# Two attention layers over a graph on eight cores: the value bias added by GpSimd, one output group of four tiles, another order of tiles between the layers

### What is the reference?

```python
# layer 0, per graph; keys in 8 chunks of 128, a softmax over each chunk of its own
q, k, v = heads(x @ Wq.T + bq), heads(x @ Wk.T + bk), heads(x @ Wv.T + bv)
scores = clip(q @ k.T / sqrt(32), -10, 10); scores[adj == 0] = -10
ctx = sum over the 8 chunks j of softmax(scores[:, j]) @ v[j]
out = layernorm(ctx @ Wo.T + bo + x) * gamma + beta
x = layernorm(x + out)
# layer 1
q, k, v = heads(x @ wq.T + bq), heads(x @ wk.T + bk), heads(x @ wv.T + bv)
scores = q @ k.T / sqrt(32); scores[adj == 0] = -inf
x = layernorm(x + softmax(scores) @ v @ wo.T + bo)
```

### What does the change do?

GROUPS goes from (0, 2), (2, 4), (4, 6), (6, 7), (7, 8) to (0, 4), (4, 6), (6, 7), (7, 8). BO and its fold on VectorE go; GpSimd multiplies the value bias by 8 and adds it to the summed contexts of blocks 0, 1 and 2, and for tile 7 TensorE adds it by one more product. VectorE, in place of GpSimd, folds the step next to last, and makes the bias masks of tiles 0 and 1 one at a time. The statistics of tiles 4 and 5 come ahead of those of tiles 6 and 7, and T1.1 and K1.1 ahead of T1.2 and K1.2. In layer 1 ScalarE copies unit 2 ahead of the exp of unit 4.

```diff
-GROUPS = ((0, 2), (2, 4), (4, 6), (6, 7), (7, 8))
+GROUPS = ((0, 4), (4, 6), (6, 7), (7, 8))
...
-     ("V0.1", 6, "act"), ("Q0.1", 6, "act"), ("BO", 6, "dve")]
+     ("V0.1", 6, "act"), ("Q0.1", 6, "act")]
     + [("O0.0", 6, "act"), ("O0.1", 4, "dve"), ("O0.2", 0, "dve"), ("T1.0", 6, "act"), ("O0.3", 3, "dve"), ("K1.0", 1, "act"),
        ("Q1.0", 2, "act"), ("V1.0", 5, "dve")]
-    + [("Q1.1", 6, "act"), ("T1.2", 4, "act"), ("T1.1", 7, "act"), ("K1.2", 4, "act"), ("K1.1", 7, "act"), ("Q1.2", 7, "act"),
+    + [("T1.1", 7, "act"), ("Q1.1", 6, "act"), ("K1.1", 7, "act"), ("T1.2", 4, "act"), ("K1.2", 4, "act"), ("Q1.2", 7, "act"),
...
         turns(2 * p - 2)
         turns(2 * p - 1)
         for g, (_, end) in enumerate(GROUPS):
-            if p == 2 * end + 1 and g < 3:
+            if p == 2 * end + 1 and g < 2:
                 slots.append((f"R{g}", "act"))
             if p == 2 * end + 3:
                 slots.append((f"O{g}", "dve"))
-    slots.append(("R3", "act"))
+    slots.append(("R2", "act"))
     turns(UNITS - 2)
     turns(UNITS - 1)
-    return slots + [("O3", "dve"), ("R4", "act"), ("O4", "dve")]
+    return slots + [("O2", "dve"), ("R3", "act"), ("O3", "dve")]
...
-        NORM_ORDER = [0, 1, 2, 4, 6, 5, 7, 3] + [2 * PARTS + g for g in range(len(GROUPS))]
+        NORM_ORDER = [0, 1, 2, 4, 6, 3, 5, 7] + [2 * PARTS + g for g in range(len(GROUPS))]
...
-            def fold_bias():
-                bank_free("BO")
-                pe.wait_ge(c_loaded, DMA)
-                pe.matmul(bank_of("BO")[:, 0:P], c_in[:, C_V:C_V + P], w_t["O0"], start=True, stop=True).then_inc(filled, 1)
...
                 for t in range(t1 - t0):
                     if part == 0:
                         pe.wait_ge(l0_added, added_by(FIRST[1] - 1))
+                        pe.wait_ge(values_biased, 2)
                     else:
+                        pe.wait_ge(values_biased, 3)
                         pe.wait_ge(l0_folded, 1)
                         pe.wait_ge(l0_clipped, 2 * STEPS - 2)
...
                 if part == 2:
+                    pe.wait_ge(values_biased, 4)
                     pe.wait_ge(l0_folded, 3)
                     mm = pe.matmul(target, context[2][:, 0:P], w_t["O0"], start=False, stop=True)
                 else:
-                    pe.wait_ge(l0_folded, 4)
+                    pe.wait_ge(values_biased, 1)
+                    pe.matmul(target, c_in[:, C_V:C_V + P], w_t["O0"], start=False, stop=False)
+                    pe.wait_ge(pair_folded, 1)
                     for k in range(2):
...
-                if s == 7:
-                    pe.wait_ge(l0_logged, s)
-                    fill("BO")
-                    fold_bias()
...
             half_scores()
+            pe.wait_ge(l0_logged, STEPS)
+            fill("T1.1")
+            turn_x1(1)
             fill("Q1.1")
             project1("Q1.1")
+            taken_from("T1.1")
+            fill("K1.1")
+            project1("K1.1")
             pe.wait_ge(l0_scaled, STEPS + 1)
             fill("T1.2")
             turn_x1(2)
-            pe.wait_ge(l0_logged, STEPS)
-            fill("T1.1")
-            turn_x1(1)
             taken_from("T1.2")
             fill("K1.2")
             project1("K1.2")
-            taken_from("T1.1")
-            fill("K1.1")
-            project1("K1.1")
             other_half_scores()
             score1(2)
             fill("Q1.2")
...
                 turn(2 * p - 2)
                 turn(2 * p - 1)
                 for g, (_, end) in enumerate(GROUPS):
-                    if p == 2 * end + 1 and g < 3:
+                    if p == 2 * end + 1 and g < 2:
                         turn_inverse(g)
                     if p == 2 * end + 3:
                         project_out1(g)
                 mix1((p - 3) // 2, (p - 3) % 2)
             mix1(T - 2, 1)
-            turn_inverse(3)
+            turn_inverse(2)
             turn(UNITS - 2)
             turn(UNITS - 1)
-            project_out1(3)
-            turn_inverse(4)
+            project_out1(2)
+            turn_inverse(3)
             mix1(T - 1, 0)
             mix1(T - 1, 1)
-            project_out1(4)
+            project_out1(3)
 
...
-            def fold_bias():
-                dve.wait_ge(c_loaded, DMA)
-                dve.wait_ge(filled, filled_by("BO"))
-                dve.scalar_tensor_tensor(out=row_of(BO0), in0=bank_of("BO")[:, 0:P], scalar=float(T), in1=row_of(BO0),
-                                         op0=ALU.mult, op1=ALU.add).then_inc(taken["dve"], 1)
-
             def make_first_clip_masks():
                 dve.wait_ge(first_adj_loaded, DMA)
                 dve.tensor_scalar(clip_mask[:, 0:N].rearrange("p (t q) -> p t q", t=2), adj_int[:, :, :], 0.0, 0.5,
...
                 dve.tensor_scalar(clip_mask[:, at:at + cols], clip_mask[:, at:at + cols], 0.0, 0.5, ALU.is_equal, ALU.subtract)\
                    .then_inc(clip_made, 1)
 
-            def make_bias_masks(t0, t1):
+            def make_bias_mask(t):
                 dve.wait_ge(adj_loaded, DMA)
-                dve.tensor_scalar(bias_mask[:, t0:t1, :], bias_mask[:, t0:t1, :], 0.0, MASKED, ALU.is_equal, ALU.mult)\
-                   .then_inc(bias_made, 1)
+                dve.tensor_scalar(bias_mask[:, t, :], bias_mask[:, t, :], 0.0, MASKED, ALU.is_equal, ALU.mult)\
+                   .then_inc(first_bias_made, 1)
+
+            def fold_pair():
+
+                sums = scaled[:, (STEPS - 2) % SCALED, :]
+                dve.wait_ge(l0_scaled, STEPS - 1)
+                dve.tensor_tensor(sums[:, 0:2 * P], sums[:, 0:2 * P], sums[:, 2 * P:4 * P], ALU.add).then_inc(pair_folded, 1)
...
-                    if s == 8:
-                        fold_bias()
...
                 if s == 16:
-                    make_bias_masks(0, 2)
+                    fold_pair()
+                    make_bias_mask(0)
             last_stats(2)
             off_mean(2)
+            make_bias_mask(1)
             affine(2)
             last_stats(3)
             off_mean(3)
+            second_stats(1)
             second_stats(2)
             affine(3)
             second_stats(3)
-            second_stats(1)
             normalise0(2)
             normalise0(3)
...
+            add_residual1(1)
+            invert(3)
+            group_stats(1)
+            norm_context(2)
+            copy_turned(UNITS - 2, 0)
+            copy_turned(UNITS - 1, 0)
             add_residual1(2)
-            invert(4)
             group_stats(2)
             norm_context(3)
-            copy_turned(UNITS - 2, 0)
-            copy_turned(UNITS - 1, 0)
-            add_residual1(3)
+            normalise1(2)
             group_stats(3)
-            norm_context(4)
             normalise1(3)
-            group_stats(4)
-            normalise1(4)
...
             deviation(6)
             take_keys1("K1.0")
             take_queries1("Q1.0")
+            deviation(3)
             deviation(5)
             deviation(7)
-            deviation(3)
+            take_turned_x1(1)
             take_queries1("Q1.1")
+            take_keys1("K1.1")
             take_turned_x1(2)
-            take_turned_x1(1)
             take_keys1("K1.2")
-            take_keys1("K1.1")
-            for u in range(5):
+            for u in range(4):
                 exp1(u)
                 if u == 1:
                     take_queries1("Q1.2")
...
                         copy_turned(1, c)
             for c in range(2):
                 copy_turned(2, c)
+            exp1(4)
             exp1(5)
             for p in range(3, PAIRS):
                 for c in range(2):
...
                 exp1(2 * p)
                 exp1(2 * p + 1)
                 for g, (_, end) in enumerate(GROUPS):
-                    if p == 2 * end + 1 and g < 3:
+                    if p == 2 * end + 1 and g < 2:
                         take_inverse(g)
                     if p == 2 * end + 5:
                         deviation(2 * PARTS + g)
+            take_inverse(2)
+            deviation(2 * PARTS + 1)
+            copy_turned(UNITS - 2, 1)
+            copy_turned(UNITS - 1, 1)
             take_inverse(3)
             deviation(2 * PARTS + 2)
-            copy_turned(UNITS - 2, 1)
-            copy_turned(UNITS - 1, 1)
-            take_inverse(4)
             deviation(2 * PARTS + 3)
-            deviation(2 * PARTS + 4)
...
+            def scale_value_bias():
+                values = c_in[:, C_V:C_V + P]
+                pool.tensor_tensor(values, values, times[:, 0:1].to_broadcast([P, P]), ALU.mult).then_inc(values_biased, 1)
+
+            def bias_values(b, cols):
+
+                pool.wait_ge(l0_scaled, FIRST[b] + 1)
+                if b == 0:
+                    pool.wait_ge(l0_added, added_by(FIRST[1] - 1))
+                pool.wait_ge(values_biased, 1)
+                pool.tensor_tensor(context[b][:, 0:cols], context[b][:, 0:cols], c_in[:, C_V:C_V + 1].to_broadcast([P, cols]),
```

(63 more changed lines are left out.)

### What did one profiled run look like?

One profiled execution on the slowest core, in us unless ns is written; L12 is line 12 of the kernel. 1 busy time (PEld: TensorE's weight loads), 2 busy tenths in 40 slices (PEclk: granted clock), 3 DMA queues, 4 the chain that ended last, 5 costly groups with the idle time before them and its releaser, 6 DMA issues.

```text
span 149.2 us, 4198 instructions; the slowest of 8 cores (148.7 to 149.3 us)
## 1 busy us (share of the span) xinstructions
PE 139.5 (94%) x1664; PEld 81.5 (55%) x1664; DVE 125.4 (84%) x243; ACT 117.9 (79%) x209; POOL 71.0 (48%) x63
## 2 busy tenths in 40 slices
PE   7889999998999988999899799999999999999990
PEld 2342242223345645677338467867776677777880
DVE  0288998989899999988969599979897998979952
ACT  3047999988899898986649998888699887998731
POOL 7800025585357999495899990891031000311210
PEclk9999999999999999999999999999999999999999
DMA  4999999599950000000202100000000100010011
GB/s 111 185 175 162 162 232 155 52 136 136 155 93 4 0 4 0 4 2 4 68 2 51 22 4 0 4 0 2 0 4 0 40 0 4 0 42 0 0 40 35
DMA packets 8467, 7.80 MB, mean 52 GB/s; under 512 B 2432, under 2 KB 6656, under 8 KB 8448
## 3 DMA queue, kind: packets, MB, share of 16 engines
q0 software_dynamic: 4976, 3.93, 21.2%
q1 hardware_dynamic: 3472, 3.61, 9.8%
HBM read 10.42 MB, written 0.52 MB: 73 GB/s over the span
## 4 chain that ended last, share of the span: by engine, by line
PE 61%; DVE 12%; ACT 11%; DMA 7%; issue 7%; POOL 0%; DVEq 0%; ACTq 0%; POOLq 0%
PE psum L539 18%; PE psum L559 9%; PE psum L521 9%; DMA clip_mask<-adj_t 7%; PE psum L459 7%; PE psum L478 6%; PE psum L444 5%; DVE stage L739 4%; ACT stage L1031 3%; ACT ring L999 2%; DVE stats L764 2%; ACT inverse L1009 2%; ACT inverse L1005 2%; PE psum L584 2%; DVE scaled L752 1%
## 5 line engine op out<-in xcount | busy, mean ns | idle before, releaser
L739 DVE SCALAR_TENSOR_TENSOR stage<-psum,clip_mask 128x1024 f32<-128x1024 f32 x32 | 37.6, 1214 | 3.0 <-DVE clip_mask L724 1.4
L1031 ACT ACTIVATE stage<-stage,row_max 128x1024 f32<-128x1024 f32 x32 | 36.5, 1147 | 2.1 <-DVE row_max L827 2.1
L837 DVE CUSTOM_DVE_ANT_0 stage<-psum,bias_mask 128x1024 f32<-128x1024 f32 x28 | 33.1, 1221 | 4.3 <-issue 4.1
L999 ACT ACTIVATE ring<-stage 128x1024 f32<-128x1024 f32 x32 | 33.5, 1052 | 3.2 <-DVE stage L739 3.2
L539 PEld LDWEIGHTS psum<-ident,stage 128*128 128x128 f32 x256 | 27.5, 141 | 13.1 <-ACT stage L1031 7.5
L539 PE MATMUL psum<-ident,stage 128*128 128x128 f32 x256 | 32.8, 279 | 0.7 <-ACT ring L1041 0.5
L1155 POOL TENSOR_TENSOR context_sum<-context_sum,scaled 128x512 f32<-128x512 f32 x11 | 14.5, 1317 | 25.9 <-DVE scaled L752 25.8
L1041 ACT ACTIVATE ring<-psum 128x512 f32<-128x512 f32 x34 | 18.4, 594 | 7.9 <-PE psum L539 7.9
L1194 POOL TENSOR_SCALAR bias_mask<-bias_mask 128x2048 bf16<-128x2048 bf16 x3 | 21.3, 7088 | 0.3 <-POOL x_tok L1185 0.2
L849 DVE COPY ring<-psum 128x512 f32<-128x512 f32 x30 | 19.5, 684 | 1.7 <-PE psum L539 1.7
L444 PE MATMUL psum<-q,k 32*128 32x128 f32 (+2 forms) x256 | 18.4, 401 | 0.6 <-DVE stage L739 0.3
(11 more groups left out here) (111 smaller groups left out, 163.6 us busy)
## 6 DMA issues: line engine op xcount, KB each, us to landing
bias_mask<-adj POOLq DMA_DIRECT2D x1, 2048.0 KB, 18.3
clip_mask<-adj_t POOLq DMA_DIRECT2D x5, 256.0 KB, 11.3
c_in<-pack_c SPq DMA_DIRECT2D x1, 768.0 KB, 9.9
adj_int<-adj_t SPq DMA_DIRECT2D x1, 512.0 KB, 6.4
clip_mask<-adj_t POOLq DMA_DIRECT2D x1, 512.0 KB, 13.1
x_tok<-x SPq DMA_DIRECT2D x1, 512.0 KB, 13.3
a_in<-pack_a SPq DMA_DIRECT2D x1, 386.5 KB, 3.9
out<-y SPq DMA_DIRECT2D x3, 128.0 KB, 1.9
```

The lines of the kernel that those rows point to most:

```text
L739: dve.scalar_tensor_tensor(out=stage[:, u % STAGE, :].rearrange("p (h n) -> p h n", h=2), in0=pair_banks(u), scalar=0.5, in1=mask_of(s)[:, ...
L837: dve.tensor_tensor_reduce(out=stage[:, u % STAGE, :], in0=psum[:, 2 * (u % 2):2 * (u % 2) + 2, :].rearrange("p b n -> p (b n)"), in1=bias ...
L999: act.activation(ring[:, u % (2 * RING), :], stage[:, u % STAGE, :], ACT.Exp, scale=EXP_SCALE0).then_inc(l0_exped, 1)
L1031: act.activation(stage[:, u % STAGE, :], stage[:, u % STAGE, :], ACT.Exp, bias=row_max[:, u:u + 1], scale=-1.0, accum_out=row_sum[:, u:u + ...
```

### How long did it take before?

| | before |
|---|---|
| time, median of 3 runs (lowest to highest) | 152.56 us (152.03 to 154.17) |
| the profiled execution: its time, its span | 151.11 us, 149.3 us (core 2) |
| PE busy | 139.5 us, 94% (share of the page's span of 149.2) |
| DVE busy | 125.4 us, 84% |
| ACT busy | 117.9 us, 79% |
| POOL busy | 71.0 us, 48% |
| chain that ended last | PE 61%, DVE 12%, ACT 11%, DMA 7%, issue 7% |

### What was predicted before the run?

Bound: tight engine handoffs in layer 0, a chain between the layers, then TensorE full from 84.66 us. Gains 0.4 + 0.2 + 0.1 + 0.15 = 0.85 us give 151.7 us, range 150.6 to 152.9.

### What happened to the run time?

The kernel needs nearly the same time, 0.46% more.

The changed kernel took 152.76 us (median of 17 runs, 151.68 to 153.81) against 152.13 us for the kernel before beside it (17 runs): ratio 1.0046, 95% interval 1.0023 to 1.0068. By the ratio that is 0.7 us more.

The account below looks back on a forecast made before the run.

Parts of the forecast that it names:

- the chain between the layers: Between the layers: tiles 6 and 7 end it near 72.0, so scores start near 74.6 against 74.81, gain 0.2 us.
- turn, copy, keys, copy, some 2.5 us: Between the layers, after tiles 6 and 7 come near 72.0: these steps take some 2.5 us until the scores start.
- The credit to GpSimd: Between the layers: GpSimd loses a fold of 1.05 us, so tiles 4 and 5 should be ready about 1.0 us sooner.
- The rival: VectorE's added work: Between the layers, set in the experiments: VectorE's added fold and masks cause the loss; old order stays at 10.4 or more.
- Dropping the bias product: Layer 0: TensorE's 0.43 us wait for VectorE's fold of BO goes, so about 0.4 us comes off.
- copying unit 2 first: Layer 1: removes TensorE's 0.50 us wait, but unit 5's transposes still wait for ScalarE; 0 to 0.2 us gained.
- the output group of four: Saves two small turns and projections' overhead, some 0.1 to 0.2 us of TensorE.
- the lump on VectorE: VectorE's work for the group of four: 0.3 us more before a unit's mask, 0.6 after; should be absorbed.
- The way to the other side: GpSimd's extra work late for output projections, VectorE's lump stalling scores, 0.5 us each beyond the gains: 153.0 us.

### Why was the prediction wrong?

The prediction was 151.7 us, 0.85 us less than before; measured was 0.7 us more, 152.76 us, inside the range but on the other side. "The stage" below is the one between the layers: from the first residual product of layer 0's last outputs (tiles 6 and 7) to the second half of tile 0's scores in layer 1. x1 is the output of layer 0; a turn is its transpose on TensorE.

**The main cause: one place in TensorE's queue.** The change puts the turn of tiles 6 and 7 behind the key product of tiles 4 and 5 on TensorE, which works its list in order. So the last tile to be ready waited for work that nothing needed sooner: its x1 came at 73.72 us, its turn at 74.50, and the next scores at 76.83, 3.11 us after the x1. With only that turn and its copy moved ahead of the key product and the key product's copy, the stage took 9.85 us instead of 10.66, and the scores came 2.31 us after the last x1. The stage took 9.37 us before the change, so this place is 0.81 of the 1.29 us lost. On ScalarE the copy of the turn was put behind another copy too, but it began 0.19 us after the turn's end, and the copy of the turn before it 0.20 us after that turn's end, so the trace shows the loss on TensorE.

**The step that failed.** It is the chain between the layers, which was to start the scores 0.2 us sooner and started them 1.29 us later in the stage. Three terms of it were wrong.

- What follows the last x1. The prediction saw that tiles 6 and 7 would end the chain, but priced "turn, copy, keys, copy, some 2.5 us", as if nothing stood ahead of them. It measured 3.11.
- When that x1 comes. It was to come at 72.0 us, about 6.6 us into the stage, with 0.7 us for VectorE's statistics of tiles 4 and 5 now ahead of it. It came 73.72 - 66.17 = 7.55 us into the stage. Before the change it came at 71.78 - 65.43 = 6.35, and 71.78 + 0.7 is already 72.5, not 72.0: with the 2.5 us behind it the forecast's own terms give scores at 75.0 against 74.81, no gain. If 72.0 was meant to hold the 0.4 us saved in layer 0, the sum counts these 0.4 us twice.
- VectorE's own added work. The fold moved from GpSimd and the second mask stand ahead of tile 7's x1, and the prediction put them at nothing. With fold and masks on VectorE and the old order of tiles, the x1 came 7.12 us into the stage; with the fold and one mask instruction as before and the new order, 7.39; with both as before, 71.15 - 64.62 = 6.53. In the first case and in the changed kernel two steps also met GpSimd's: a mask took 0.84 us against 0.42 for the next, tile 6's affine step 0.77 against 0.35. In the new order VectorE also waited 0.32 us for ScalarE ahead of tile 7's last step, where the statistics of tiles 4 and 5 had stood.

The credit to GpSimd was too large as well. Without the fold of 1.05 us, tiles 4 and 5 were to be ready about 1.0 us sooner; they came 72.86 - 66.17 = 6.69 us into the stage against 72.45 - 65.43 = 7.02, so 0.33 sooner. GpSimd had waited 1.49 us for VectorE's statistics there before the change and waited 1.72 after it.

**The rival: VectorE's added work.** It is a real second cause. With the order as before and fold and masks left on VectorE the stage took 10.14 us; with both undone, 9.55; with the new order alone, 10.38. So in the old order VectorE's work costs 0.59 us (0.39 the fold, 0.20 the cut mask), in the new order 0.28, which goes with the fold, as making both masks in one instruction alone left the stage at 10.67; the new order costs 0.83 alone and 0.52 on top. The two do not add up, since tiles 4 and 5 and tiles 6 and 7 race to the same scores. That the place of one turn costs 0.81 and the whole new order only 0.52 on top means that the rest of the new order gains 0.29.

**Layer 0: right, and mis-sized.** Dropping the bias product was to give 0.4 us; the stage from the seventh step's sums to the output product went from 32.15 to 31.46, 0.69 us. Over the step where the product stood it was 0.87 us (4.04 to 3.17): TensorE had waited 0.43 us for VectorE's fold of the bias, and the product ahead of it took another 0.42 between starts, which the prediction left out. Of the 0.87 us 0.18 was lost again in the later steps. GpSimd's addition of the bias ended at 45.58, 0.56 us ahead of its use, so it cost nothing.

**Layer 1: right in sum.** Forecast were 0.1 us for copying unit 2 first and 0.15 for the output group of four; the stage gave 0.23. Copying unit 2 first gave none: from the scores to TensorE's first mix both kernels took the same (87.35 - 74.81 = 12.54 us before, 89.36 - 76.83 = 12.53 after), as the wait for a copy became a wait for the exp of the next unit. So, by elimination and not by a run of its own, the gain is that of the group of four; the lump on VectorE was absorbed, as forecast.

**The way to the other side.** The forecast named 153.0 us, by GpSimd's bias coming late and VectorE's lump stalling the scores, 0.5 us each. Its terms do not add up to that figure (151.7 + 1.0 = 152.7, or 152.56 + 1.0 = 153.6 with the gains gone), and neither happened. That the measured time lies near it is luck.

**What the stages leave open.** The three stages give +0.36 us, the ratio +0.7. The code ahead of the seventh step is the same in the changed kernel and in its edits, and there the edits start no later than the kernel before: on the middle core of each trace the seventh step's sums began at 32.7 to 33.1 us in the six edits, at 33.0 before and at 33.4 in the changed kernel. Four edits were run several times beside the kernel before, whose middle core span was 148.8 us. Theirs differed from it by -0.1 us with the old order (the stages give -0.15), +0.1 with fold and masks as before (+0.1), -0.75 with both (-0.74) and +0.45 with both masks in one instruction (+0.4). So nothing shows that the change adds to the start. The middle core span of the changed kernel's own 17 runs was 149.6, 0.4 above what its stages give, and that 0.4 stays open.

One part may be the granted clock. Where the turn of tiles 6 and 7 stood behind the key product, 16 of 248 core spans had a mean granted clock of 0.990 or less; in the other kernels 1 of 272. The three such cores that have a trace fell to 0.50 behind the scores' wait and took 0.66 to 0.74 us longer in the last stage. In the changed kernel's 17 runs such a core was the slowest only once, so this is a small part at most there; no run tested it.

### What carries over to other kernels?

When tiles race to one join, find the last one after the change, not before it, and walk its whole path through every in-order queue: anything that isn't ready earlier or needed sooner should stand behind it. Here one turn and one copy, moved ahead of a key product that nothing needed sooner, took back 0.81 us. And work moved from an idle engine to the one that carries the chain can cost nearly its full time, even where it shortens the other's: a fold of 0.42 us moved off GpSimd cost 0.39 us in the old order of tiles, while GpSimd only waited longer. In the new order fold and masks together cost 0.28.

### What did the runs show that was not expected?

- VectorE and GpSimd lengthened each other by when they started. A bias mask of 1024 elements in bf16 took 0.84 us where GpSimd's operation still had 0.55 us to run, and 0.44 where it had 0.16; each time it ended 0.28 or 0.29 us after GpSimd's. In turn GpSimd's addition that started 0.03 us after the second mask took 0.97 us against 0.72. The Trainium skill's page "SBUF — State Buffer", section "Who interferes with whom", says "Issue order, not op shape, decides who blocks."; these rows agree with a wait for the other's end.
- The stages repeat closely: over eight cores the stage between the layers differed by at most 0.03 us within each kernel, far less than the 0.7 us between the two kernels. A trace of one execution settles what a stage costs where whole times do not; it says nothing on the start, which moved by 2 us between the cores of one execution.
- The wait removed by copying unit 2 first came back at the next semaphore almost whole: 0.50 us for a copy, then 0.55 us for an exp.
- After the same waits between the layers one core of eight ran its scores at a granted clock of 0.50 and took 72.89 us for the last stage; the other seven took 72.21 to 72.24.
